# The flag of a clip tested once instead of once for each step of an attention, and constant products in TensorE's waits of three layers

**Profiler page.** How to read it: one execution, slowest core, us unless ns; L and a number is a source line. 1 busy time by engine, 2 the same in 40 slices (tenths; PEclk the granted TensorE clock), 3 DMA queues, 4 the chain that set the end, 5 groups by cost and what they waited for, 6 DMA issues and landing times.

```text
span 346.7 us, 7813 instructions
## 1 busy us (share of the span) xinstructions
PE 271.3 (78%) x3060; PEld 164.9 (48%) x3061; DVE 233.9 (67%) x585; ACT 174.1 (50%) x316; POOL 50.7 (15%) x175
## 2 busy tenths in 40 slices
PE   0009595878786997799999996787999999849854
PEld 0003323335343876744445553274666666535742
DVE  4888999968789957559534445675667677165734
ACT  3749896765637655130002000566777878702530
POOL 3213030800000200200002002012222222110002
PEclk9999878999999999899999999887899999965975
DMA  6990000000006998770000000000000000000001
GB/s 173 265 368 14 1 2 0 1 3 2 2 2 136 219 223 212 218 309 16 0 0 0 2 0 0 1 0 2 5 5 4 5 5 6 6 1 0 4 2 30
DMA packets 6320, 19.41 MB, mean 56 GB/s; under 512 B 1156, under 2 KB 2692, under 8 KB 5252
## 3 DMA queue, kind: packets, MB, share of 16 engines
q1 hardware_dynamic: 6277, 18.82, 19.8%
HBM read 12.07 MB, written 0.26 MB: 36 GB/s over the span
## 4 chain that ended last, share of the span: by engine, by line
PE 57%; DVE 28%; ACT 7%; issue 3%; POOL 3%; DMA 1%; DVEq 0%; ACTq 0%; POOLq 0%
PE PS L1121 53%; DVE sm L763 5%; DVE sm L700 3%; DVE yq L772 2%; DVE big L821 2%; DVE w L923 2%; POOL rstd L325 2%; ACT sa L418 1%; DVE sm L922 1%; POOL yq L349 1%; DVE yq L830 1%; PE PS L1315 1%; PE PS L1236 1%; ACT yq L418 1%; DVE tern L712 1%
## 5 line engine op out<-in xcount | busy, mean ns | idle before, releaser
L1075 DVE TENSOR_REDUCE sm<-PS 128x1 f32<-128x512 f32 x64 | 43.1, 688 | 21.4 <-PE PS L1121 20.6
L600 ACT ACTIVATE yq<-PS,sm 128x512 f32<-128x512 f32 x44 | 29.8, 687 | 10.6 <-PE PS L1121 9.9
L325 POOL TENSOR_TENSOR rstd<-veps,mhalf 128x1 f32<-128x1 f32 x24 | 12.6, 549 | 142.7 <-DVE veps L635 142.7
L1121 PE MATMUL PS<-sa,w 128*32 128x36 f32 (+1 forms) x320 | 30.8, 280 | 2.4 <-ACT w L553 2.4
L1121 PE MATMUL PS<-yq 128*128 128x384 f32 x96 | 31.1, 486 | 0.0
L1121 PE MATMUL PS<-yq,big 99*128 99x128 f16 x256 | 26.1, 226 | 4.7 <-issue 2.0
L418 ACT ACTIVATE big<-PS,cols,sm 128x512 f32<-128x512 f32 (+1 forms) x32 | 27.1, 887 | 2.2 <-PE PS L1121 2.1
L530 ACT COPY xT<-PS 128x512 f32<-128x512 f32 x5 | 2.9, 588 | 49.9 <-PE PS L1315 49.9
L1121 PE MATMUL PS<-big,yq 96*128 96x512 f16 x64 | 25.6, 405 | 2.6 <-ACT yq L418 2.6
L1121 PE MATMUL PS<-diag,ones 128*128 128x128 f32 x14 | 4.1, 379 | 29.9 <-DVE diag L680 20.8
L1121 PEld LDWEIGHTS PS<-yq,big 99*128 99x128 f16 x256 | 17.3, 100 | 17.4 <-issue 14.8
(11 more groups left out here) (251 smaller groups left out, 558.2 us busy)
## 6 DMA issues: line engine op xcount, KB each, us to landing
big<-yq SPq DMA_DIRECT2D x24, 256.0 KB, 5.2
cx<-ctx_in SPq DMA_DIRECT2D x8, 384.0 KB, 10.2
w<-w_in SPq DMA_DIRECT2D x9, 256.0 KB, 5.1
yq<-w_in SPq DMA_DIRECT2D x1, 2304.0 KB, 10.7
wa<-wa_in SPq DMA_DIRECT2D x1, 1156.0 KB, 17.9
sa<-wx_in SPq DMA_DIRECT2D x1, 768.0 KB, 13.8
rows<-rows_in SPq DMA_DIRECT2D x1, 580.0 KB, 15.6
tern<-rows_in SPq DMA_DIRECT2D x1, 512.0 KB, 8.9
```

Of the source, the lines that this page charges most:

```text
L325: pool.tensor_tensor(rstd[:, t:t + 1], veps[:, t:t + 1], mhalf[:, t:t + 1], ALU.pow)\
L600: nc.scalar.activation(pt(i), PS[:, ST_BANK[i % 2], :], ACT.Exp, scale=s1(M_ES))\
L1075: V.tensor_reduce(s1(M_MX + i % 8), PS[:, S_BANK[i % 3], :], AX, ALU.max, negate=True)\
L1121: return nc.tensor.matmul(o, lhsT, rhs, start=start, stop=stop, **kw)
```

**Old kernel.**

- runs: 349.13, 349.15, 346.26 us; median 349.13
- profiled execution: 348.56 us; its span 346.7 us
- granted TensorE clock, mean: 0.923 of full speed
- busy, share of the span: PE 78%, PEld 48%, DVE 67%, ACT 50%, POOL 15%
- the three layers: about 24 to 74 us of the span
- long attention: about 224 to 304 us of the span

**Computes.**

```
attn = jnp.einsum('bhqd,bhkd->bhqk', q, k) * scale
attn = jnp.clip(attn, -CLAMP, CLAMP)
attn = jax.nn.softmax(attn, axis=-1)
```

**Change tried.** The tests leave the steps. On TensorE the whole loop of the long attention becomes a function with the two forms of `transposed_scores`, and stands twice in the program: the clipped loop under `in_bounds == 0` first, the plain one under `in_bounds != 0` behind it. On VectorE the loop also stands twice, the plain one first. Where the flag is set, TensorE thus jumps over the clipped loop before its first step, and VectorE over it after its last one. Beside this, 25 constant products (`keep_busy`) of 512 columns, whose results nobody reads, are put into TensorE's list at five places of the layers. The first nine stand behind a wait for a part of the context, the five of layer 1 behind a wait for the last evacuation of layer 0.

```diff
+            def long_maxima(clipped):
+                for b in range(B + 2):
+                    for r in range(R):
...
-                        with dve.If(in_bounds == 0):
-                            clip(i)
+                            if clipped:
+                                clip(i)
...
+            n_links = links[0]
+            with dve.If(in_bounds != 0):
+                long_maxima(False)
+            links[0] = n_links
+            with dve.If(in_bounds == 0):
+                long_maxima(True)
@@ the layers, TensorE
+            def keep_busy(bank, n):
+                for _ in range(n):
+                    mm(PS[:, bank, :], noff[:, :], noff4)
+            pe.wait_ge(ld_ctx[6], 16)
+            keep_busy(5, 9)
             for layer in range(3):
...
                     mm(PS[:, 4, 128:256], A("wr"), nsinn, start=False).then_inc(s["ft_ps"], 1)
+                    pe.wait_ge(s["ctx_ev"], evacuated(0, NCH - 1))
+                    keep_busy(3, 5)
                     pe.wait_ge(s["casts"], 1)
...
                     pe.wait_ge(s["ctx_sums"], 1)
+                    keep_busy(6, 6)
...
                 spread_max()
+                if layer == 0:
+                    keep_busy(5, 3)
...
                     mm(PS[:, 6, 384:512], ft[:, 1, :], sinm, start=False).then_inc(s["lin_ps"], 1)
+                    keep_busy(5, 2)
@@ the long attention, TensorE
-                with pe.If(in_bounds == 0):
+                if clipped:
...
-                with pe.If(in_bounds != 0):
+                else:
                     products(0, 99, True).then_inc(s["lt_ps"], 1)
...
+            with pe.If(in_bounds == 0):
+                long_attention(True)
+            with pe.If(in_bounds != 0):
+                long_attention(False)
```

More of the change, by code:

```diff
@@ L1064, in to_features @@
                 V.tensor_copy(qTs[:, tile(t)], PS[:, O_BANK[t % 2], 0:128]).then_inc(s["lo_ev"], 1)
[L1066 to L1070, removed]
-                        with dve.If(in_bounds == 0):
-                            clip(i)
[L1073 to L1078, removed]
-                            clip_transposed(R * b + r - LAG_T)
[L1080 to L1086, removed]
@@ new lines, in long_maxima @@
+            def long_maxima(clipped):
+                for b in range(B + 2):
+                    for r in range(R):
+                        if b < B:
+                            i = R * b + r
+                            dve.wait_ge(s["ls_ps"], i + 1)
+                            if clipped:
+                                clip(i)
+                            if r == 0 and b >= 2:
+                                dve.wait_ge(s["ls_parts"], b - 1)
+                            V.tensor_reduce(s1(M_MX + i % 8), PS[:, S_BANK[i % 3], :], AX, ALU.max, negate=True)\
+                                .then_inc(s["ls_max"], 1)
+                        if clipped and 0 <= R * b + r - LAG_T < R * B:
+                            clip_transposed(R * b + r - LAG_T)
+                        done = b - COLLECT_LAG
+                        if done >= 3 and done % 4 == 3 and r == 2:
+                            collect(done // 4)
+                        if done >= 3 and done % 4 == 0 and r in (0, 1):
+                            (reciprocals, normalise)[r](done // 4 - 1)
+                        if done >= 3 and done % 4 == 0 and r == 3:
+                            to_features(done // 4 - 1)
@@ L1440, in maxima_rows, with transposed_scores @@
                 last.then_inc(s["ls_rows_ps"], 1)
-            def transposed_scores(i):
+            def transposed_scores(i, clipped):
                 b, r = i // R, i % R
@@ L1493, in heads_to_features, with long_attention @@
                 nc.tensor.transpose(PS[:, O_BANK[t % 2], 0:128], tmp[:, t, :], ident).then_inc(s["lo_tp"], 1)
[L1495 to L1514, removed]
+            def long_attention(clipped):
+                pe.wait_ge(s["kst_done"], 6 * R * 16)
+                pe.wait_ge(s["key_ones"], 16)
+                for n in range(R * B + LAG_O - 1):
+                    b, r = n // R, n % R
+                    if n < R * B:
+                        scores(n)
+                    if 0 <= n - LAG_T < R * B:
+                        transposed_scores(n - LAG_T, clipped)
+                    if (b, r) in VALUE_STEPS:
+                        context_values(2, VALUE_STEPS.index((b, r)))
+                    if n % 2 and n >= LAG_O:
+                        for i in (n - LAG_O, n - LAG_O + 1):
+                            outputs(i // 4, i % 4)
+                    if r == ROWS_AT and 1 <= b <= B:
+                        maxima_rows(b - 1)
+                    done = b - COLLECT_LAG
+                    if done >= 3 and done % 4 == 3 and r == 3:
+                        sums_to_tokens(done // 4)
+                    if done >= 3 and done % 4 == 0 and r == 2:
+                        heads_to_features(done // 4 - 1)
+            with pe.If(in_bounds == 0):
+                long_attention(True)
+            with pe.If(in_bounds != 0):
+                long_attention(False)
             sums_to_tokens(T - 1)
```

**Outcome.** Change in run time: -2.7%.

| | before | after |
|---|---|---|
| runs taken together, median (lowest to highest) | 349.14 us (346.26 to 350.46, 4 runs) | 339.79 us (339.23 to 341.78, 4 runs) |
| profiled execution, its span | 348.56, 346.7 us | 340.16, 338.3 us |
| granted clock, mean | 0.923 | 0.940 |

The ratio is 0.9733, with a 95% interval of 0.9685 to 0.9782: 9.35 us faster by the medians, 8.4 in the two profiled spans. The helper `mm` has line 1129 now, VectorE's maximum of the long attention line 1077.

What follows compares the result with a forecast made beforehand. TensorE was taken to set the pace in the long attention, with hidden holes from its tests. Gains of 4.7 + 1.6 + 1.0 + 0 + 0.6 = 7.9 us led to 341.2 us, range 337.5 to 345.0.

Steps and rivals of the forecast that it cites:

- rival (a): Start of the long attention: clock stays up, 3.5 us gained there, 0.45 per batch in the middle; 338.7 us, chance 0.14.
- Middle: Middle stretch of the long attention: without TensorE's tests each of 11.8 batches gains 0.4, together 4.7 us.
- Start: Start of the long attention: four uncovered releases lose about 0.4 each; with the clock effect uncertain, 1.6 us gained.
- End: End of the long attention: last eight transposed_scores have no scores to cover the tests; 1.0 us, between 0.5 and 1.7.
- VectorE's tests: Long attention: VectorE's 128 tests lie beside waits, so removing them gains zero.
- The jumps: Jumps over the clipped loops: hidden behind waits, cost taken as 0 in a range of 0 to 2.4 us.
- The 25 products: Layers: a shorter spreading and an earlier second evacuation gain 0.6 us, bounds -0.3 and 1.2; layers 1 and 2 nothing.
- (b): Long attention: the tests were hidden, the hole is a semaphore or bank delay and stays; 346.7 us, chance 0.08.
- (c): Before the first scores: TensorE's jump needs many fetches in a row and stalls the path; 352.6 us, chance 0.04.

Runs made afterwards that it cites:

- kernel 4: The changed kernel with TensorE's two tests put back in each transposed_scores, in one loop; VectorE's loop stands twice: 348.38 us.
- kernel 5: The changed kernel with one test, the one that is taken, put back in each plain transposed_scores of TensorE: 345.57 us.
- kernel 9: The kernel before, with all its tests, plus nine constant products in three TensorE waits at the start of the long attention: 348.10 us.
- kernel 3: The changed kernel with VectorE's two tests put back in each step, in one loop; TensorE's loop stands twice: 340.16 us.
- Kernel 6: The changed kernel, but TensorE waits for all that the first scores needs before it tests the flag and jumps: 342.52 us.
- 2: The kernel before with only the 25 constant products added, the tests left in the steps: 348.98 us.
- 8: The changed kernel with 48 more constant products in TensorE's waits after the layers: 335.42 us.
- kernel 10: The changed kernel with more constant products after the layers, as in 8 but without the ten at the long attention's end: 334.54 us.
- 1: The changed kernel without the 25 constant products, only the doubled loops: 339.66 us.
- 11: The kernel 10 without the 25 constant products of the layers: 335.14 us.

**Why the prediction came out as it did.**

The forecast, 341.2 us, is 1.4 above the median measured, and its range holds it. That median also lies 1.1 above the 338.7 of rival (a), so it is nearer to this rival's time than to the forecast's. That the sum came so close is in part luck, as the terms show:

- **Middle, 4.7 taken, 4.2 measured: right in mechanism.** The hidden hole was the two tests; kernel 4 put it back with them, and kernel 5 most of it with one. A batch gained 0.41, as summed (0.51 less 0.1). The multiplication by 11.8 was too much, for the batch of the earlier trace rows does not stand for all: of eleven batches in a row, by the starts of their `transposed_scores`, eight gained 0.37 to 0.46, and three (4.43, 4.31 and 4.10 long before) only 0.13 to 0.25, in the mean 0.36. The lower bound of 4.2 was the value. The 0.22 of two compare-and-branches by the Trainium skill ("Advanced Engine Details and Errata", "Control Flow Timing") would have made it 2.6; the measured taken test alone, 213 ns, is twice that page's 108.
- **Start, 1.6 taken, 3.15 measured: the step that failed.** It held that the clock falls at the start of the long attention with TensorE "that busy". With shorter holes ahead, it did not fall: PE was busy 2.85 of the 3.49 us from 235.42 on, around the first `transposed_scores`, where the earlier trace rows has 2.04. This was rival (a)'s condition, given 0.14. Its price was too high as well, 2.7 for the clock where kernel 9 shows 1.4. The tests themselves were sized well, as four releases of 0.4 each: they gave 1.35 between the first and the tenth `transposed_scores`, and the last 0.4 are the release of the first one (0.46 to 0.05).
- **Rival (a)'s 0.45 per batch** did not come: 0.36 in the mean.
- **End, 1.0 taken, 1.03 measured.** Three of the seven distances between the last eight `transposed_scores` shrank by 0.32 to 0.39 each, the others by under 0.1, together 1.25 (6.34 to 5.09), and 0.23 went again on the way to the diagonal. The 1.0 was a middle between two bounds, so that it fits so well is luck.
- **VectorE's tests, 0 taken**: 0.6 in kernel 3's profile, in two waits for the normalisation. The prediction looked at `maxima_rows` alone; what came late was the transpose of the normalised values.
- **The jumps, 0 taken: right.** 3.40 us under a wait of 5.7: TensorE reached the jump with the first of the eight products (219.13), as taken. Kernel 6 shows the cover gone: a hole 4.18 longer, 2.45 of it regained, so 1.7, inside the range of 0 to 2.4. The price by three or four fetches in a row came near the 3.40, but by luck: the jump holds one.
- **The 25 products, 0.6 taken.** 1.17 in the profile, by the two effects named (spreading 0.49, evacuations unbroken); layers 1 and 2 gave nothing, as said. Over eight profiles with them (after, 2, 3, 4, 5, 6, 8, 10) the first layer took 15.5 on average, between 14.90 and 16.52, without them (before, 1, 9, 11) 16.1: 0.6. In 3 and 6, with 16.28 and 16.52, the clock was at the lower level from 25 to 32. In no pair of kernels do the runs resolve it (after and 1, 2 and before, 10 and 11), so what they are worth in the time stays open.
- **Rivals (b) and (c)** fall: the holes went with the tests, and the jump's stall, 3.40, is far from the some 16 us that (c) needs.

Two things the sum did not hold, 1.20 and 0.93, took back in the profiled execution what the start (1.55) and the layers (0.57) brought beyond it. The one is the context, which landed later. The other is the stretch at half clock near 140, in front of the long attention, which was 6.8 us in place of 3.4: it was 3.4 or 6.8 long in the profiles of 2 to 5, which have the 25 products, and 3.4 or 10.2 in 1 and 9, which have not, and the way from the layers (line 837) to the first `scores` follows it (149.7 to 150.0 us with 3.4, 150.7 to 151.0 with 6.8, 152.2 with 10.2). What decides its length from one execution to the next stays open; in 8, 10 and 11, with six products in the self attention near 140, it is gone.

The last block's 1.0 was not forecast either. It is the clock of this one execution (0.68 to 0.70), as kernels 1, 5, 6 and 9 show, and kernel 10 shows how much more lay there.

**What to carry to other kernels.**

A test in an engine's list costs nothing while the list is ahead, and about its whole length where the engine has just waited: look for "issue" behind a release, and price it from the distance of starts. Before extrapolating one period of a loop, take the mean over the stretch. Then count what the shorter holes do to the clock: in the long waits of TensorE, products that nobody reads brought another 4.5 to 5 us here, as long as nothing waited for stands behind them.

**What the runs showed of the hardware.**

- By the records of the branches a taken test on TensorE mostly lasts 213 ns (51 of 64 in the kernel before; 7 of them last 330 to 339), one not taken 75. On VectorE a taken test lasts 56 ns (126 of 128 in the kernel before).
- TensorE's far jump over the clipped loop lasts 3.33 to 3.77 us in the eight profiles that have it, and each time one packet of the queue q8 moves in it, 0.88 to 1.33 us long. The rest of the jump is much the same in all eight, 2.36 to 2.50 us. VectorE's jump over its own clipped loop, at 291.0, has a record of 0.067 us; its copy was still running (290.99 to 291.28), and VectorE starts nothing more before 296.38, so whether a fetch followed is not seen.
- In the three profiles with two tests for each step and no products at the start (before, 2 and 4) TensorE's clock fell to 1.2 GHz for 6.8 us there, after PE had been busy 2.04 to 2.19 of 3.49 us. With one test (kernel 5, one profile: 1.00 from 238.5 to 245.3) and with none it did not fall.
